# Padded images, q and k: another layout of the DRAM scratch, with fewer and longer loads

## What was changed

The scratch of the padded images, which held one row of 324 floats for each of the 128 channels, now holds for each of 32 channel positions its four quadrants one behind the other (`PROW` = 1296 floats). A store writes each channel to its place in that order. A shift is then an offset of one float in a run of 1296, and one DMA with overlapping source rows fills all 96 partitions: three loads of 128 runs of 1288 bytes become one of 96 runs of 5184 bytes. The scratch is two floats longer, and these are zeroed once at the start.

The scratch of k has the quadrants of a position side by side as well: its store writes runs of 512 bytes where it wrote 1024, and its loads read 96 runs of 2048 bytes where they read 384 of 512. A load whose source repeats with stride 0 fills 64 partitions with two copies of the high part, and a second fills the low part. For q the store is as it was; one load fills 64 partitions with high and low interleaved, a second the high part again. The pairs that meet on a partition are the same three products in another order.

```diff
+KROW = QUADS * PIX
+PROW = QUADS * PAD * PAD
...
+            for dram in (pad2_dram, pad3_dram):
+                sp.dma_start(bass.AP(dram.tensor, QC * PROW, [[1, 1], [1, TAP - 1]]),
+                             p_lo[0:1, 0, 0:4].bitcast(F32)).then_inc(s_q_zero, 16)
...
             def load_shifts(i, stack, padded):
 
-                src = padded.rearrange("(g p) n -> p g n", g=QUADS)
-                for dx in range(TAP):
-                    dst = stack[QC * dx:QC * (dx + 1)].rearrange("p g y x -> p g (y x)")
-                    sp.dma_start(dst[:, :, 0:SHIFTED], src[:, :, dx:dx + SHIFTED]).then_inc(s_stack[i], 16)
+                src = bass.AP(padded.tensor, 0, [[1, TAP], [PROW, QC], [1, PROW]])
+                sp.dma_start(stack[0:STACK].rearrange("p g y x -> p (g y x)"), src).then_inc(s_stack[i], 16)
+
+            def store_quads(dram, tile, s):
+
+                dst = bass.AP(dram.tensor, 0, [[PAD * PAD, QUADS], [PROW, QC], [1, PAD * PAD]])
+                sp.dma_start(dst, tile[:].rearrange("p y x -> p (y x)")).then_inc(s, 16)
 
             def load_k(stack):
 
-                by_quadrant = k_dram.rearrange("(g p) part n -> part p g n", g=QUADS)
-                for c, part in enumerate((0, 1, 0)):
-                    sp.dma_start(stack[QC * c:QC * (c + 1)], by_quadrant[part]).then_inc(s_k_stack, 16)
+                high = bass.AP(k_dram.tensor, 0, [[2 * KROW, QC], [0, 2], [1, KROW]])
+                low = bass.AP(k_dram.tensor, KROW, [[2 * KROW, QC], [1, KROW]])
+                for rows_, src in ((slice(0, 2 * QC), high), (slice(2 * QC, STACK), low)):
+                    sp.dma_start(stack[rows_].rearrange("p g n -> p (g n)"), src).then_inc(s_k_stack, 16)
 
             def load_q(stack):
 
-                for c, part in enumerate((0, 0, 1)):
-                    src = bass.AP(q_dram.tensor, part * QH * PIX, [[QROW, QC], [QGROUP, QUADS], [1, QH * PIX]])
-                    sp.dma_start(stack[QC * c:QC * (c + 1)].rearrange("p g w r i -> p g (w r i)"),
-                                 src).then_inc(s_q_stack, 16)
+                both = bass.AP(q_dram.tensor, 0, [[QROW // 2, 2 * QC], [QGROUP, QUADS], [1, QH * PIX]])
+                high = bass.AP(q_dram.tensor, 0, [[QROW, QC], [QGROUP, QUADS], [1, QH * PIX]])
+                for rows_, src in ((slice(0, 2 * QC), both), (slice(2 * QC, STACK), high)):
+                    sp.dma_start(stack[rows_].rearrange("p g w r i -> p g (w r i)"), src).then_inc(s_q_stack, 16)
...
-                    sp.dma_start(pad2_dram, xn2[:].rearrange("p y x -> p (y x)")).then_inc(s_pad[2], 16)
+                    wait(sp, s_stack[2], 16 * st.last(CV2))
+                    store_quads(pad2_dram, xn2, s_pad[2])
...
-                    sp.dma_start(k_dram, k_split[:]).then_inc(s_k_nat, 16)
+                    wait(sp, s_k_stack, 16 * 2 * st.last(WQK))
+                    sp.dma_start(bass.AP(k_dram.tensor, 0, [[PIX, QUADS], [KROW, 2 * QC], [1, PIX]]),
+                                 k_split[:]).then_inc(s_k_nat, 16)
...
-    k_dram = nc.dram_tensor("k_scratch", [C, 2, PIX], F16).ap()
-    pad2_dram = nc.dram_tensor("xn2_scratch", [C, PAD * PAD], F32).ap()
-    pad3_dram = nc.dram_tensor("xn3_scratch", [C, PAD * PAD], F32).ap()
+    k_dram = nc.dram_tensor("k_scratch", [QC, 2, QUADS, PIX], F16).ap()
+    pad2_dram = nc.dram_tensor("xn2_scratch", [QC * PROW + TAP - 1], F32).ap()
+    pad3_dram = nc.dram_tensor("xn3_scratch", [QC * PROW + TAP - 1], F32).ap()
```

More of the change, by code:

```diff
@@ L327, in step @@
                     sp.wait_ge(gn_ev[2]["xn"], st.this(CV2))
-                    wait(sp, s_stack[2], 16 * TAP * st.last(CV2))
-                    sp.dma_start(pad2_dram, xn2[:].rearrange("p y x -> p (y x)")).then_inc(s_pad[2], 16)
+                    wait(sp, s_stack[2], 16 * st.last(CV2))
+                    store_quads(pad2_dram, xn2, s_pad[2])
                 if st.on(PD3):
                     sp.wait_ge(gn_ev[3]["xn"], st.this(PD3))
-                    wait(sp, s_stack[3], 16 * TAP * st.last(PD3))
-                    sp.dma_start(pad3_dram, xn3[:].rearrange("p y x -> p (y x)")).then_inc(s_pad[3], 16)
+                    wait(sp, s_stack[3], 16 * st.last(PD3))
+                    store_quads(pad3_dram, xn3, s_pad[3])
                 if st.on(CV2):
@@ L348, in step @@
                     sp.wait_ge(ev["qklo"], st.this(WQK))
-                    wait(sp, s_q_stack, 16 * COPIES * st.last(WQK))
+                    wait(sp, s_q_stack, 16 * 2 * st.last(WQK))
                     if st.first(WQK):
-                        sp.wait_ge(s_q_zero, 16)
+                        sp.wait_ge(s_q_zero, 16 * 3)
                     diagonal = bass.AP(q_dram.tensor, 0, [[HD * QROW + WS, QUADS * QH], [QROW, HD],
@@ L354, in step @@
                     sp.dma_start(diagonal, q_split[:].rearrange("p c (w i) -> p (c w) i", w=NW)).then_inc(s_q_nat, 16)
-                    wait(sp, s_k_stack, 16 * COPIES * st.last(WQK))
-                    sp.dma_start(k_dram, k_split[:]).then_inc(s_k_nat, 16)
+                    wait(sp, s_k_stack, 16 * 2 * st.last(WQK))
+                    sp.dma_start(bass.AP(k_dram.tensor, 0, [[PIX, QUADS], [KROW, 2 * QC], [1, PIX]]),
+                                 k_split[:]).then_inc(s_k_nat, 16)
                 if st.on(WSM) and not st.tail():
@@ L441, in first_conv @@
             def first_conv(st):
-                pe.wait_ge(s_stack[2], 16 * TAP * st.this(CV2))
+                pe.wait_ge(s_stack[2], 16 * st.this(CV2))
                 wait(pe, ev["outs"], st.t - CV3 + 1)
@@ L456, in step @@
                 if st.on(CV3):
-                    pe.wait_ge(s_stack[3], 16 * TAP * st.this(CV3))
+                    pe.wait_ge(s_stack[3], 16 * st.this(CV3))
                     wait(pe, ev["x3"], st.last(CV2))
@@ L484, in step @@
                         pe.wait_ge(s_bias_lo[GPSIMD], 2)
-                    pe.wait_ge(s_k_stack, 16 * COPIES * st.this(WSM))
-                    pe.wait_ge(s_q_stack, 16 * COPIES * st.this(WSM))
+                    pe.wait_ge(s_k_stack, 16 * 2 * st.this(WSM))
+                    pe.wait_ge(s_q_stack, 16 * 2 * st.this(WSM))
                     wait(pe, ev["exp0"], st.last(WSM))
```

## What the kernel has to compute

```python
x = x + linear_attention(gn(x))      # 8 heads of 16, softmax of k over the 256 pixels
x = x + window_attention(gn(x))      # 16 heads of 8, four 8x8 windows, table bias and shift mask
x = x + relu(conv3x3(gn(x), kernel, groups=8) + bias)
x = x + conv3x3(gn(x), W, groups=32)

def _gn(v, G=32, eps=1e-05):         # mean and variance over the pixels of 4 channels
    ...
    return ((g - m) / jnp.sqrt(s + eps)).reshape(v.shape)

# window attention, per window w
attn = jnp.einsum('wihd,wjhd->whij', q, k)
...
attn = jax.nn.softmax(attn, axis=-1).reshape(n * NW, N_HEAD, WS, WS)
out = jnp.einsum('whij,wjhd->wihd', attn, v)
```

## The kernel as it stood

| | us |
|---|---|
| median of 3 runs (lowest, highest) | 339.41 (338.28, 340.41) |
| profiled execution, time | 340.45 |
| profiled execution, span | 338.7 |
| PE busy in the span | 258.1 (76%) |
| DVE busy | 173.5 (51%) |
| ACT busy | 149.7 (44%) |
| POOL busy | 105.0 (31%) |
| DMA packets, bytes | 57469, 48.33 MB |

### Profiler output for the unedited kernel

One profiled execution on the slowest core, in us unless ns is written; L12 is line 12 of the kernel. 1 busy time (PEld: TensorE's weight loads), 2 busy tenths in 40 slices (PEclk: granted clock), 3 DMA queues, 4 the chain that ended last, 5 costly groups with the idle time before them and its releaser, 6 DMA issues.

```text
span 338.7 us, 9046 instructions
## 1 busy us (share of the span) xinstructions
PE 258.1 (76%) x3546; PEld 184.9 (55%) x3546; DVE 173.5 (51%) x494; ACT 149.7 (44%) x358; POOL 105.0 (31%) x66
## 2 busy tenths in 40 slices
PE   0347487889899989999998989999897595938133
PEld 0225275666668666767666676767574554533011
DVE  4235453747666656748575666667573535222010
ACT  2454246365646555573656555655636022400000
POOL 2963104150614141432506051414334114141010
PEclk9999579989999999999999999999999878765695
DMA  5931616446777868777677777787877385160612
GB/s 143 262 123 17 131 25 127 102 96 146 170 159 181 169 168 168 185 177 177 166 178 172 160 186 155 186 180 188 187 155 173 87 180 155 23 172 2 172 37 72
DMA packets 57469, 48.33 MB, mean 143 GB/s; under 512 B 22100, under 2 KB 50644, under 8 KB 57300
## 3 DMA queue, kind: packets, MB, share of 16 engines
q1 hardware_dynamic: 57428, 47.77, 60.0%
HBM read 35.49 MB, written 12.12 MB: 141 GB/s over the span
## 4 chain that ended last, share of the span: by engine, by line
PE 35%; DMA 29%; SPq 11%; DVE 11%; issue 7%; ACT 3%; POOL 2%; ACTq 0%; DVEq 0%; POOLq 0%
PE bank L387 11%; DMA xn_scratch<-xn 8%; DMA stack<-xn_scratch 7%; DMA q_scratch<-q_split 6%; DMA k_stack<-k_scratch 5%; SPq L306 5%; PE bank L533 4%; DVE neg_max L610 3%; DMA q_spread<-max_t 2%; SPq L312 2%; PE bank L454 2%; PE bank L414 2%; PE bank L510 2%; POOL rstd L840 2%; PE bank L417 2%
## 5 line engine op out<-in xcount | busy, mean ns | idle before, releaser
L840 POOL TENSOR_TENSOR rstd<-var_eps,minus_half 128x4 f32<-128x4 f32 x21 | 21.2, 1009 | 193.1 <-DVE var_eps L577 190.1
L833 POOL TENSOR_TENSOR p_lo<-p,p_hi 128x1024 f16<-128x1024 f32 x32 | 67.4, 2128 | 25.9 <-DVE xn L586 25.9
L387 PE MATMUL bank<-stack,conv_w 128*32 128x256 f32 x768 | 55.4, 427 | 16.2 <-DMA stack<-xn_scratch 16.2
L610 DVE TENSOR_REDUCE neg_max<-bank 128x16 f16<-128x1024 f32 x32 | 39.0, 1220 | 33.6 <-PE bank L417 33.6
L726 ACT ACTIVATE squared<-x_all 128x256 f32<-128x256 f32 x48 | 19.9, 415 | 65.9 <-DVE x_all L705 42.8
L387 PEld LDWEIGHTS bank<-stack,conv_w 128*32 128x32 f32 x768 | 23.5, 119 | 34.5 <-DMA stack<-xn_scratch 18.3
L414 PE MATMUL bank<-k_stack,q_spread 96*128 96x64 f16 x512 | 35.7, 195 | 7.4 <-DMA k_stack<-k_scratch 7.1
L414 PEld LDWEIGHTS bank<-k_stack,q_spread 96*128 96x128 f16 x512 | 34.0, 99 | 11.5 <-DMA k_stack<-k_scratch 10.9
L721 ACT ACTIVATE p<-bank 128x1024 f32<-128x1024 f32 x32 | 32.8, 1025 | 13.2 <-PE bank L402 12.8
L417 PE MATMUL bank<-mirror,bias 128*128 128x64 f16 x512 | 35.5, 195 | 0.0
L417 PEld LDWEIGHTS bank<-mirror,bias 128*128 128x128 f16 x512 | 34.0, 99 | 0.8 <-issue 0.3
(11 more groups left out here) (92 smaller groups left out, 478.5 us busy)
## 6 DMA issues: line engine op xcount, KB each, us to landing
stack<-xn_scratch SPq DMA_DIRECT2D x96, 161.0 KB, 3.4
q_spread<-q_scratch SPq DMA_DIRECT2D x48, 256.0 KB, 4.2
xn_scratch<-xn SPq DMA_DIRECT2D x32, 162.0 KB, 2.9
k_stack<-k_scratch SPq DMA_DIRECT2D x48, 64.0 KB, 4.4
q_scratch<-q_split SPq DMA_DIRECT2D x16, 128.0 KB, 3.8
k_scratch<-k_split SPq DMA_DIRECT2D x16, 128.0 KB, 3.7
out_ct<-out_sb SPq DMA_DIRECT2D x16, 128.0 KB, 3.1
x_all<-in_x SPq DMA_DIRECT2D x1, 1024.0 KB, 11.7
```

The costliest lines, as they stand in the source:

```text
L387: mm = pe.matmul(dst[QC * g:QC * (g + 1)], weights[:, dy, g, :], stack[:, g, dy:dy + SIDE, 0:SIDE], start=(dy == 0), stop=(dy == TAP - 1))
L610: dve.tensor_reduce(neg_max[:, cut], s_b[c][:].rearrange("p (a j) -> p a j", j=WS), AX_X, ALU.max, negate=True).then_inc(ev[f"max{c}"], 1)
L833: pool.tensor_tensor(p_lo[:, wx, :], p[:, wx, :], p_hi[:, wx, :], ALU.subtract).then_inc(ev[f"plo{wx}"], 1)
L840: pool.tensor_tensor(rstd[:], var_eps[:], minus_half[:], ALU.pow).then_inc(batch_ev["rstd"], 1)
```

## On the chip

Change in run time: +62.3%.

| | before | after |
|---|---|---|
| median | 342.28 us (6 runs, those beside the change's among them) | 556.9 us (6 runs) |
| ratio | | 1.623, 95% interval 1.612 to 1.634 |
| PE busy in the span | 258.1 us | 317.8 us |
| DMA packets, bytes | 57469, 48.33 MB | 43168, 48.41 MB |

A forecast was written before the change was run, and what follows sets the result against it. TensorE nearly bounds the steady steps, waiting on SyncE's queue; the tail is bound by its normalise, store, load, convolve chain. Gains 5 + 3 + 1 = 9 us from 339.4 give 330.4 us; predicted 330.5 us, range 323 to 337.5 us.

The forecast's parts named there:

- the one long load to land in about the same 3.2 to 3.5 us: Tail steps: the merged stack load lands about as now (3.19 us), so each of five steps gains 0.6 us.
- the case against it: Stack load: 96 runs of 5 KB spread worse over the DMA engines, landing 2 us later; about 345 us.
- The strongest way to the other side: Stack load spread worse over engines, 2 us later, over 1 us lost per tail step; about 345 us, no separate chance.
- The chance of 0.07 for slower: Whole kernel: chance 0.07 of slower by over 1%, beside 0.78 for faster and 0.15 for within 1%.
- TensorE would cover delays in the steady part: Steady steps: TensorE has work and waits only 1.5 us for convolution stacks from 60 to 270 us.
- the 8 us of waits in the steady part: TensorE, 60 to 270 us: waits of 6.5 us for k's stacks and 1.5 us for convolutions'; 5 us won back.
- Six issues fewer in a step, 2.7 us: SyncE's queue, full step: four shift loads and two q and k loads fewer, about 0.45 us each.
- the gain expected from the tail: Behind the last image: two issues fewer on each step's chain, 0.6 us a step, 3 us over five steps.
- the sum: Whole kernel: 5 us steady part, 3 us tail, 1 us filling steps, 9 us in all off 339.4 us.

## Looking back

### Why the prediction was wrong

The main cause: one load now fills a whole convolution stack, and its source names the 3 shifts as the outermost dimension, so it runs on 3 of the 16 DMA engines. The share of the DMA engines while it runs alone is 0.19 (3/16), and it takes 11.9 us where the three loads of the kernel before took 4.0 from the first issue to the last landing. With only the two outer dimensions of that source exchanged, so that 32 positions stand outermost and the same 96 overlapping runs of 5184 bytes are read, the load took 4.1 us and the kernel 363.4 us instead of 556.9: 193 of the 215 us. The profile gives the engines' mean share and not which of them work, so the number three is inferred from the share; that the order of the two dimensions costs the time is shown directly.

The second cause is the store of a padded image. Its DRAM side names 4 quadrants outermost, the share while it runs alone is 0.24, and it takes 4.1 us where it took 2.1. With the kernel before and nothing but this order of the scratch, the time was 362.0 us against 340.5, 21.5 us more. With the layout of k and the loads of q and k changed alone it was 342.4 against 340.0.

The waits that the diff marks as new ahead of the padded stores and of k's store (`wait(sp, s_stack[2], ...)`, `wait(sp, s_k_stack, ...)`) stand at the same places in the kernel before, with the counts that three loads needed; they are nothing new in the kernel after.

The Trainium skill, page "DMA: Bandwidth & Descriptors", section "Why a DMA increments its semaphore by 16 and not by 1", states that the number of engines is the largest k up to 16 that divides the sizes of the slowest dimension, leaving out those of size 1, on both sides. By that rule 3 against 96 partitions gives 3, and 4 against 128 gives 4; the traces agree, with shares of 0.19 and 0.24.

Point by point:

- "I expect the one long load to land in about the same 3.2 to 3.5 us." This is the step that failed. The forecast gave the merged load the landing time of a small one and kept its spread over the DMA engines as it was; that it might be spread worse stood only as the case against it. It took 11.9 us alone, and 16 us as the later of two in flight.
- The strongest way to the other side was named rightly: that the one load is spread worse over the engines. It was sized at a landing 2 us later, just over 1 us a step with the saved issues taken off, and 345 us in all, from nothing in the profile. The landing came 8.7 us later (11.9 against 3.2), 7.9 us with the issues taken off (11.9 against 4.0), and the time was 557 us. The chance of 0.07 for slower was far too low with that doubt unsettled: the shapes of both sides stand in the diff.
- That TensorE would cover delays in the steady part, since it waited for stacks of the convolutions only 1.5 us from 60 to 270 us, did not survive a load of this size. SyncE's queue held up k's store for 11.3 us, and the step went from 15.4 to 30.6 us. With 32 positions outermost in the load that issue was back at 0.6 us. Of the 8 us of waits in the steady part 5 were to be won back; the waits for a convolution's stack alone came to 97.8 us from 90 to 480 us.
- Six issues fewer in a step, 2.7 us, were judged a gain on SyncE's queue, and brought none. Two of the six belong to q and k; with that part alone the kernel took 342.4 us, 0.9% more than before. TensorE waited 4.2 us less for k's stack in it and 6.9 us more for the row of maxima, so the waits moved. Even dealt out well, the one long load took 4.1 us against 4.0 for three issues and their landing, so the gain expected from the tail was not there either.
- The padded stores have no term in the sum, though the change gives them another order in DRAM; that is a cost put at nothing without a reason. They doubled, from 2.1 to 4.1 us each, with runs and bytes as before, and this alone is worth some 21 us.
- TensorE's busy time rose from 258.1 to 317.8 us with the same matmuls, as the mean granted clock of the profiled execution fell from 0.91 to 0.72 (0.74 in the three shortest). While it waited for a stack the granted clock was 0.50, the level of 1.2 GHz. With 32 positions outermost in the load the mean was 0.89 and the busy time 264.1 us. The slower matmuls are a part of the 215 us that comes and goes with the waits, not a second cause beside them.

### What to carry to other kernels

When transfers are merged, write down the outermost dimension of both sides of the new one before counting runs and bytes: a 3 or a 4 there cost more here than all the issues that were saved. If a small dimension must be in the pattern, put it inside a large one and let the order of partitions follow it, as the weights' layout could here. Cutting the transfer up is no free way out: with each padded store and k's store in four pieces the kernel took 352.6 to 364.1 us, where with whole stores three of four runs took 362.3 to 363.8 and the layout of before 340. A low mean DMA share beside long waits for DMA in a profile is the sign of it: look at a stretch in which the transfer runs alone, and compare its share with n/16 for a small n. A well spread transfer need not reach 1: the shares here were 0.50 to 0.64.

### What the runs showed of the hardware

- A second transfer on the same few engines adds nothing: stack loads with 3 outermost moved 60 to 78 GB/s at a share of 0.19, one alone or two in flight. If that is three engines, it is an estimated 20 to 26 GB/s for each. In the kernel before, a stack's three loads moved 160 GB/s alone and the six of two stacks 239.
- SyncE stalls in the issue of a later transfer of other data when earlier ones on few engines are still under way: k's store took up to 11.4 us to issue behind the slow stack loads and 0.6 us behind spread ones. In the kernel before with stack loads of 3 outermost in short runs, where k's store was untouched, it took 3.4 us instead of 0.7. The chain of waits then names the wrong line first: k's store with 21%, when the change of q and k alone was worth 0.9%.
- One load of 486 KB with 32 outermost landed no sooner (4.1 us) than three of 161 KB with their two extra issues (4.0 us).
- On few engines long runs were no help: 11.9 us with 96 runs of 5184 bytes, 9.7 us with 384 of 1288 bytes in four loads.
